# Layer 3's latent attention in a function of its own, with the quarters of its score work at other places in the order

## What was changed

`turned_attention` is cut in two: `rotary_attention` holds layer 0's instructions in the order they had, and `latent_attention` is layer 3's. A function that no stage called, `softmax_attention`, is gone. In `latent_attention` the scores of a sequence are made in two calls of two 32-row groups (steps 0 and 2) where before one call made all four; the maximum of a quarter stands one step behind its clip, with the clip of the next quarter between them; the exponentials, transposes, weighted sums, reciprocal, output projection and residual each stand one to three steps later than before. The projections ahead of the scores are moved by a step or two as well, with waits that say when `front`, their PSUM bank, is free. Arithmetic and instructions per sequence are the same; the waits, their order and the split of the scores differ.

```diff
-def turned_attention(nc, core, dram, tag, latent=False):
-    LAG = 1 if latent else 0
-    NORMALISE, TURN, PROJECT, SECOND, VARIANCE, MIX, VALUE = -15, -12, -10, -9, -8, -5, -8
-    PLACE, LAY = (-5, -4) if latent else (-3, -3)
-    EXP, TURN_P, WEIGH, DIVIDE, OUT = 1 + LAG, 2 + LAG, 7 + LAG, 8 + LAG, 9 + LAG
-    FORWARD, D = 3, OUT // NS
+def latent_attention(nc, core, dram, tag):
+    NORMALISE, TURN, PROJECT, DOWN, UP, LAY = -15, -12, -11, -8, -6, -5
+    CLIP, TOP, EXP, TURN_P, WEIGH, DIVIDE, OUT, RESIDUAL = 1, 2, 3, 4, 9, 10, 11, 12
+    FORWARD, D = 3, RESIDUAL // NS
...
 # POOL
-                    if latent and real(b):
-                        need(pool, "clipped", b, 4, c + 1)
-                        at = slice(4 * c, 4 * c + 4)
+                    now, k = quad(b, c, CLIP)
+                    if now:
+                        at = slice(4 * k, 4 * k + 4)
+                        need(pool, "clipped", now, 4, k + 1)
                         pool.tensor_tensor(probs[:, at, :], probs[:, at, :], spread(w["decay"][:, :], 1, 4), ALU.mult)\
                             .then_inc(s["decayed"], 1)
...
 # DVE, for c in range(NS)
                     done = item(b, c, DIVIDE)
                     if done:
                         divide(chain, done)
-                        now, k = quad(b, c, 1)
-                        if now:
-                            maxima(now, k)
-                        nxt = item(b, c, LAY)
-                        if nxt:
-                            lay_keys(nxt)
-                        if real(b):
-                            clip(b, c)
+                    nxt = item(b, c, LAY)
+                    if nxt:
+                        lay_keys(nxt)
+                    now, k = quad(b, c, CLIP)
+                    if now:
+                        clip(now, k)
+                    now, k = quad(b, c, TOP)
+                    if now:
+                        maxima(now, k)
-                    done = item(b, c, OUT)
+                    done = item(b, c, RESIDUAL)
                     if done:
                         residual(chain, done)
...
 # PE
-            def scoring_wide(b):
-                need(pe, "q_ready", b)
-                need(pe, "k_ready", b)
-                need(pe, "clipped", b, 4, 0)
-                for g in range(4):
-                    rows = slice(g * SLOT, (g + 1) * SLOT)
-                    last = mm(scores[g // 2][:, g % 2, :], q[b[1] % U][rows, :], kblk[b[1] % 2][rows, :, :].rearrange("p h t -> p (h t)"))
-                last.then_inc(s["scores_done"], 2)
+            def scoring(b, p):
+                need(pe, "q_ready", b)
+                need(pe, "k_ready", b)
+                need(pe, "clipped", b, 4, 2 * p + 2 - 4)
+                for a in range(2):
+                    rows = slice((2 * p + a) * SLOT, (2 * p + a + 1) * SLOT)
+                    last = mm(scores[p][:, a, :], q[b[1] % U][rows, :], kblk[b[1] % 2][rows, :, :].rearrange("p h t -> p (h t)"))
+                last.then_inc(s["scores_done"], 1)
...
+            def front_free(b):
+                need(pe, "k_ready", b)
+                need(pe, "v_ready", b)
...
-                    if real(b) and latent and c == 0:
-                        scoring_wide(b)
+                    if real(b) and c % 2 == 0:
+                        scoring(b, c // 2)
```

More of the change, by code:

```diff
@@ new lines, in rotary_attention, with count, number, back @@
+        s |= {n: st.sem(n) for n in ("mixed_ready", "sq_ready", "var_ready", "hrstd_ready", "mix_step", "placed_ready")}
+        n_loads = 16 * (len(names) + 1)
+        block = ctx.enter_context(nc.Block())
+        def count(b, per=1, extra=1):
+            i, at = b
+            return at * per + extra if i is None else i * (U * per) + (at * per + extra)
+        def number(b):
+            return count(b, 1, 0)
+        def back(b, d):
+            return (b[0], b[1] - d)
+        def real(b):
+            return b[0] is not None or 0 <= b[1] < batch
@@ new lines, in need, with item, quad @@
+        def need(eng, sem, b, per=1, extra=1):
+            if b[0] is not None:
+                eng.wait_ge(s[sem], count(b, per, extra))
+            elif count(b, per, extra) > 0:
+                eng.wait_ge(s[sem], min(count(b, per, extra), per * batch))
+        def item(b, c, slot):
+            d, at = divmod(slot, NS)
+            return back(b, d) if at == c and real(back(b, d)) else None
+        def quad(b, c, slot):
+            d, k = divmod(c - slot, NS)
+            return (back(b, -d), k) if real(back(b, -d)) else (None, None)
@@ new lines, in walk @@
+        def walk(eng, body, first, last):
+            for n in range(-FORWARD, 2 * U):
+                body((None, n), first)
+            with eng.Fori(0, (batch - 2 * U) // U - 1) as i:
+                links = None
+                for u in range(U):
+                    links = body((i, 2 * U + u), links)
+                if links is not None:
+                    links.close()
+            for n in range(batch - U, batch + D + 1):
+                body((None, n), last)
+        @block.sync
@@ new lines, in _, with normalise, body @@
+        def _(sp):
+            for n in names:
+                sp.dma_start(w[n][tuple((slice(None) for _ in dram[n].shape))], dram[n]).then_inc(s["loaded"], 16)
+            sp.dma_start(mask_f[:, :], dram["causal"]).then_inc(s["loaded"], 16)
+            sp.wait_ge(s["loaded"], n_loads)
+        @block.gpsimd
+        def _(pool):
+            pool.wait_ge(s["loaded"], n_loads)
+            pool.wait_ge(s["consts"], 1)
+            def normalise(b):
+                n, e = (number(b), b[1] % 2)
+                need(pool, "xt_done", b, 1, -1)
+                pool.tensor_tensor(xn[e][:, :], core.x[:, n, :], core.rstd[:, n, :].broadcast_to([P, P]), ALU.mult).then_inc(s["pool_step"], 1)
+                need(pool, "pool_step", b)
+                pool.tensor_tensor(xn[e][:, :], xn[e][:, :], core.nmr[:, n, :].broadcast_to([P, P]), ALU.add).then_inc(s["xn_ready"], 1)
+            def body(b, _):
+                for c in range(NS):
+                    nxt = item(b, c, NORMALISE)
+                    if nxt:
+                        normalise(nxt)
+                    nxt = item(b, c, MIX)
+                    if nxt:
+                        e = nxt[1] % 2
+                        flat = mixed[e][:, :, :, :].rearrange("p a h f -> p (a h) f")
+                        need(pool, "mixed_ready", nxt)
+                        need(pool, "hrstd_ready", nxt)
+                        pool.tensor_tensor(flat, flat, spread(hrstd[e][:, :], 2, HD), ALU.mult).then_inc(s["mix_step"], 1)
+                        need(pool, "mix_step", nxt)
+                        need(pool, "placed_done", nxt, 1, -1)
+                        pool.tensor_tensor(placed[e][:, :, :, :], mixed[e][:, :, :, :], spread(shift[:, :, :], 2, HEADS), ALU.add).then_inc(s["placed_ready"], 1)
+                    nxt = item(b, c, VARIANCE)
+                    if nxt:
+                        e = nxt[1] % 2
+                        need(pool, "var_ready", nxt)
+                        need(pool, "mix_step", nxt, 1, -1)
+                        pool.tensor_tensor(hrstd[e][:, :], hvar[e][:, :], minus_half[:, :], ALU.pow).then_inc(s["hrstd_ready"], 1)
+            normalise((None, 0))
+            walk(pool, body, None, None)
@@ new lines, in _, with maxima, divide, residual @@
+        @block.vector
+        def _(dve):
+            once = Chain(dve, s["first_step"])
+            for r in range(U):
+                once.link(dve.memset(v[r][:, :, :], 0.0))
+            dve.wait_ge(s["loaded"], n_loads)
+            dve.memset(minus_half[:, :], -0.5)
+            dve.tensor_copy(ident_b[:, :], core.ident[:, :])
+            dve.tensor_copy(causal_b[:, :], mask_f[:, :])
+            gb = W("gb")[:, :].rearrange("p (s a f) -> p s a f", s=2, a=2)
+            cos, sin = (w["rope"][:, 0:HD], w["rope"][:, HD:2 * HD])
+            once.link(dve.tensor_tensor(gain_a[:, :, :], gb[:, 0, :, :], spread(cos, 1, 2), ALU.mult))
+            once.link(dve.tensor_tensor(shift[:, :, :], gb[:, 1, :, :], spread(cos, 1, 2), ALU.mult))
+            for lo, odd in ((0, 1), (HD // 2, 0)):
+                half = slice(lo, lo + HD // 2)
+                once.link(dve.tensor_tensor(gain_b[:, :, half], gb[:, 0, :, odd:HD:2], spread(sin[:, half], 1, 2), ALU.mult))
+                once.link(dve.tensor_tensor(swapped_beta[:, :, half], gb[:, 1, :, odd:HD:2], spread(sin[:, half], 1, 2), ALU.mult))
+            once.link(dve.tensor_tensor(shift[:, :, :], shift[:, :, :], swapped_beta[:, :, :], ALU.add))
+            for table in (gain_a, gain_b, shift):
+                once.link(dve.tensor_scalar(table[:, 0, :], table[:, 0, :], q_scale, None, ALU.mult))
+            groups = W("w_ab")[:, :].rearrange("p (h f) -> p h f", f=HD)
+            once.link(dve.tensor_reduce(w_mean[:, :], groups, AX.X, ALU.add))
```

(217 more changed lines are left out.)

791 lines of the change are left out of this document (86 added, 705 removed).

## The computation

```python
def _L3_attn_ref(x, Wq, Wk, Wv, Wo, W_down_kv, W_up_k, W_up_v):   # 16 heads of 8
    q, k, v = x @ Wq, x @ Wk, x @ Wv
    latent_kv = (k + v) @ W_down_kv
    k_rec, v_rec = latent_kv @ W_up_k, latent_kv @ W_up_v
    scores = einsum('bhqd,bhkd->bhqk', heads(q), heads(k_rec)) * scale
    scores = clip(scores, -1e4, 1e4) * decay
    attn = softmax(clip(scores, -1e4, 1e4), axis=-1)
    out = einsum('bhqk,bhkd->bhqd', attn, heads(v_rec))
    return out @ Wo

x = x + _L3_attn_ref(layernorm(x), ...)
```

## Where the time went without the edit

| what | us |
|---|---|
| time before, median of 3 runs (10078.87 to 10091.33) | 10089.55 |
| the profiled execution: its own time | 10094.42 |
| the profiled execution: its span | 10092.6 |
| PE busy in the span | 7097.1 (70%) |
| DVE busy in the span | 6291.5 (62%) |
| ACT busy in the span | 4060.0 (40%) |
| POOL busy in the span | 2101.9 (21%) |
| layer 3's attention: first to last clip (start times) | 7168.9 to 8036.6 |

### One profiled run, no edit

One profiled execution on the slowest core, in us unless ns is written; L12 is line 12 of the kernel. 1 busy time (PEld: TensorE's weight loads), 2 busy tenths in 40 slices (PEclk: granted clock), 3 DMA queues, 4 the chain that ended last, 5 costly groups with the idle time before them and its releaser, 6 DMA issues. The chain is left out here.

```text
span 10092.6 us, 171257 instructions
## 1 busy us (share of the span) xinstructions
PE 7097.1 (70%) x53370; PEld 4812.9 (48%) x53433; DVE 6291.5 (62%) x16011; ACT 4060.0 (40%) x11071; POOL 2101.9 (21%) x2888
## 2 busy tenths in 40 slices
PE   6989998997545559853340006777676678879999
PEld 4657775665434447621210004665444467745554
DVE  6765555665666668858758884774455544356565
ACT  5855553332333334432150002776555544422222
POOL 6852220000000002200006660552244300000000
PEclk9989998998555559976665555778777788889999
DMA  1000000000000000000030001000000000000000
GB/s 31 0 8 14 13 13 18 0 0 2 0 0 0 0 11 8 8 2 0 8 105 0 0 0 37 0 0 4 3 0 0 14 0 0 0 21 1 0 0 17
DMA packets 107220, 86.17 MB, mean 9 GB/s; under 512 B 31946, under 2 KB 95888, under 8 KB 105872
## 3 DMA queue, kind: packets, MB, share of 16 engines
q1 hardware_dynamic: 106670, 80.72, 2.7%
q10 hardware_dynamic: 290, 2.59, 0.1%
HBM read 56.53 MB, written 22.54 MB: 8 GB/s over the span
## 5 line engine op out<-in xcount | busy, mean ns | idle before, releaser
L2456 ACT ACTIVATE L_ffn_act<-L_ffn_g 128x512 f32<-128x512 f32 x608 | 363.1, 597 | 1366.5 <-PE L_ffn_u L2523 1343.9
L2356 DVE TENSOR_TENSOR L_ffn_hid<-L_ffn_act,L_ffn_u 128x512 f32<-128x512 f32 x576 | 396.2, 688 | 589.4 <-ACT L_ffn_act L2456 548.5
L2521 PE MATMUL L_ffn_g<-L_ffn_xT,L_ffn_w_g 128*128 128x512 f32 x1344 | 696.1, 600 | 0.9 <-ACT L_ffn_xT L2434 0.9
L2479 PEld LDWEIGHTS L_ffn_y<-L_ffn_w_d,L_ffn_hid 128*128 128x128 f32 x4864 | 604.8, 191 | 184.1 <-issue 112.3
L2479 PE MATMUL L_ffn_y<-L_ffn_w_d,L_ffn_hid 128*128 128x128 f32 x4864 | 676.0, 282 | 18.0 <-DVE L_ffn_hid L2358 16.2
L3827 PE MATMUL L_attn_out_y<-L_attn_out_w_o,L_attn_out_ot 128*128 128x128 f32 x128 | 50.9, 502 | 894.2 <-ACT L_attn_out_ot L3816 894.2
L2523 PE MATMUL L_ffn_u<-L_ffn_xT,L_ffn_w_u 128*128 128x512 f32 x1216 | 621.9, 593 | 0.0
L969 POOL TENSOR_TENSOR L_xattn_xn<-x_all,rstd_all 128x128 f32 (+1 forms) x64 | 25.6, 400 | 2202.1 <-ACT L_xattn_keys L1073 2202.1
L3827 PEld LDWEIGHTS L_attn_out_y<-L_attn_out_w_o,L_attn_out_ot 128*128 128x128 f32 x128 | 32.0, 310 | 910.1 <-ACT L_attn_out_ot L3816 895.9
L1978 ACT ACTIVATE L_attn_E<-L_attn_turned 128x512 f32<-128x512 f32 x512 | 308.8, 603 | 351.1 <-PE L_attn_turned L2054 350.7
L2358 DVE TENSOR_TENSOR L_ffn_hid<-L_ffn_hid,L_ffn_wb 128x512 f32<-128x512 f32 x576 | 396.4, 688 | 64.6
(11 more groups left out here) (645 smaller groups left out, 19344.6 us busy)
## 6 DMA issues: line engine op xcount, KB each, us to landing
L_xattn_kraw<-in_ctx_slots SPq DMA_DIRECT2D x64, 77.0 KB, 2.3
L_xattn_vmain<-in_ctx SPq DMA_DIRECT2D x128, 32.0 KB
L_xattn_vrest<-in_ctx SPq DMA_DIRECT2D x256, 6.5 KB
L_xattn_rzd<-L_xattn_rz SPq DMA_DIRECT2D x64, 64.0 KB, 1.9
L_attn_scratch_q<-L_attn_in_conv_q SPq DMA_DIRECT2D x16, 256.0 KB, 2.3
L_attn_scratch_k<-L_attn_in_conv_k SPq DMA_DIRECT2D x16, 256.0 KB, 2.8
L_attn_scratch_v<-L_attn_in_conv_v SPq DMA_DIRECT2D x16, 256.0 KB, 3.1
L_attn_rec_k<-L_attn_scratch_k SPq DMA_DIRECT2D x1, 4096.0 KB
```

The lines of the kernel that those rows point to most:

```text
L2356: chain.link(dve.tensor_tensor(hid[j][:, :], act_t[j][:, :], up[j][:, :], ALU.mult))
L2456: act.activation(act_t[j][:, :], gp[j][:, :], ACT.Silu).then_inc(s["act_ready"], 1)
L2479: last = pe.matmul(yp[:, t, :], hid[j][:, t * P:(t + 1) * P], w["w_d"][:, k, :], start=(k == 0 and t == 0), stop=(gated and k == NCHK - 1) ...
L2521: last = pe.matmul(gp[j][:, :], w["w_g"][:, k, :], xT[p][:, :], start=True, stop=True)
```

## Timing with the edit

The kernel now needs 2.6% less time.

The changed kernel takes 9826.32 us (median of 4 runs, 9819.81 to 9829.28) against 10090.44 us for the kernel before (10078.87 to 10091.95): a ratio of 0.974, with a 95% interval of 0.9723 to 0.9757, or 264 us less. The forecast was 9,880 us with 9,810 to 9,950 as its range.

What follows compares the result with a forecast made beforehand. DVE's order of work was taken to bound layer 3's attention: 8.1 + 0.3 + 1.9 = 10.3 us a sequence, about 220 us less over 64, minus some 10 us drain. Forecast 9,880 us, range 9,810 to 9,950.

Steps and rivals of the forecast that it cites:

- The order on DVE sets the pace: Layer 3's attention: DVE's order of work, with two waits, sets the 13.75 us a sequence, while no engine is full.
- a clip and a maximum hide the 1.27 us decay: Layer 3, DVE: about 1.3 us of other quarters' work covers POOL's decay, shrinking that wait from 2.8 to some 0.3 us.
- The wait for the weighted sums mostly stays: Layer 3, DVE before the reciprocal: about 4 us of other work beside a 5.5 to 6.5 us chain leaves 1.9 us.
- DVE's own work: Layer 3's attention: DVE is busy 8.1 us a sequence, and the change removes none of it.
- The sum: Layer 3, a sequence: 8.1 us work plus waits of 0.3 and 1.9 us make 10.3 us, 3.4 us less.
- The drain: A longer drain takes some 10 us off the gain of about 220 us over 64 sequences.
- PE pays for the split: Layer 3's scores on PE: two pairs of 1.13 us at clock 1.00 against one 2.09 us block at 0.75.
- that fits if the clock rises: Layer 3, PE: the split's cost fits under 10.3 us if the clock rises, otherwise the weighted-sum wait lengthens.
- The split opens the gate for the scores: Layer 3, PE: scores for the first pair can start once half of the previous sequence is clipped; no size given.
- The engines' fixed orders could lock the quarters one behind the other: Layer 3: each quarter's clip-to-transpose chain locks at low clock, 14.3 us a sequence, 10,125 us; slower given 0.04.

## Afterwards

### Why the prediction was right

The main cause of the 264 us: two waits of DVE were cut in every sequence of layer 3, the one for POOL's decay (2.8 us to 0.2) and the one for the weighted sums (2.6 us to 1.3), and with PE's gaps closed its clock went from 0.75 to 1.00. A sequence went from 13.75 to 9.39 us. Runs on the kernel before tell the parts. With the clip put ahead of the maximum alone, the first wait went and the stretch from first to last clip fell from 867.7 to 721.9 us (146 us). With the scores split and the weighted sums put ahead of the transpose of x, and nothing else, the second wait went and it fell to 718.6 us (149 us). With all three moves it fell to 600.9 us, as in the changed kernel (597.1 us); the two halves together give a little less than their sum.

- *The order on DVE sets the pace, its work stays the same, and a clip and a maximum hide the 1.27 us decay.* Right for the decay: the wait left is 0.2 us a sequence where 0.3 was forecast. The order on DVE is half of the story: alone it brought the 146 us.
- *The wait for the weighted sums mostly stays, 1.9 us.* This term was mis-sized. It measured 1.29 us a sequence. The chain beside DVE's other work (exponentials, transposes, projection, sums) was reckoned at 5.5 to 6.5 us, with 1.55 us for the first half of the sums as at the low clock. In a sequence of the changed kernel it took 5.1 us, from the end of a maximum at 7405.20 us to the reciprocal at 7410.32, with 1.08 us for that half at a granted clock of 1.00; DVE was occupied otherwise for 3.8 us of it, which had been put at about 4.
- *DVE's own work, 8.1 us a sequence.* It came out as 7.6 us (406.28 us for 53.25 sequences). 0.31 us of the difference is the copy of the statistics, whose row fell from 0.48 to 0.17 us: what the sum took for work held a wait for POOL (see the last section). The rest was not followed up.
- *The sum.* Forecast 8.1 + 0.3 + 1.9 = 10.3 us, measured 7.6 + 0.2 + 1.3 = 9.1 us and 0.3 us of small gaps. Over 64 sequences that is 58 us less than forecast, and why the time came out 54 us below the forecast, near the low end of its range. The drain, put at some 10 us, measured 10.1 us (from the last clip to the end of the span).
- *PE pays for the split, and that fits if the clock rises.* Right, and this was the side on which the forecast stayed cautious: PE is busy 8.8 us a sequence at 1.00, less than the 9.6 us at 0.75, though the scores in it grew from 2.09 to 2.25 us. Over the stretch from first to last clip the clock rose as PE's idle share fell: 0.75 with 31% idle before, 0.82 with 25% in the changed kernel with the split undone, 0.99 with 7% in the changed kernel. The Trainium skill, "TensorE: Matmul & The Clock Gate", section "What's actually happening", has it that "the default state is throttled, and activity releases the throttle"; these stretches agree, 0.75 to 0.99 as PE's idle time shrank. One run shows a price of the clock: with the split and the clip order but the sums left in their place, a sequence took 9.8 to 10.0 us where the sums ran at full clock and 10.8 to 12.2 us where they did not. It does not set the time alone: the two halves of the change took nearly the same stretch (721.9 and 718.6 us) at 0.84 and 0.92. How much of the 264 us is the clock was not run by itself.
- *The split opens the gate for the scores.* True, but alone it was worth nothing: with the split alone the stretch went from 867.7 to 909.2 us. PE then waited up to 4.0 us at the next item of its list, the transpose of x, which needs DVE's laying of the keys, and the sums stood behind that instead. In the changed kernel the split is needed all the same: with it alone undone there, the time rose to 10011.71 us, as PE waited 2.9 us a sequence for the last clip and the reciprocal 3.3 us for the sums. The forecast did not see that the split pays only when the next gate ahead of the sums is opened too: by laying the keys a step earlier, as the changed kernel does, or by putting the sums ahead of the transpose of x.
- *The engines' fixed orders could lock the quarters one behind the other, 10,125 us.* This did not happen to the changed kernel. The kernel before with the split alone took 10130.83 us, by the related route just told.

### What to carry to other kernels

When two engines with fixed lists wait for each other, look at which item stands *ahead of* the awaited work in the other engine's list, and what that item waits for: here weighted sums whose inputs were ready stood behind scores, or a transpose, that hung on a late DVE item. Taking one such gate away can move the wait to the next gated item, so one part of a reordering, tried alone, can show nothing and still be needed. Where a second engine works between two instructions of the first, put other work of the first between them that is as long as the second's.

### What the runs showed of the hardware

The DVE row of the 128 x 2 copy of the statistics grew from 0.17 to 0.48 us or 0.56 us when it started during a decay on POOL, and ended with it. Timelines of the kernel before, of the kernel before with all three moves, and of the changed kernel:

```profile
7611.60 1.27 POOL L1812 TENSOR_TENSOR L_attn_probs<-L_attn_probs,L_attn_decay_s 128x512 f32<-128x512 f32 x1 [0.47 <-DVE L_attn_probs L1882]
...
7612.42 0.48 DVE L153 COPY stat_all<-L_attn_mv 128x2 f32 x1
```

```profile
7498.79 1.27 POOL L1812 TENSOR_TENSOR L_attn_probs<-L_attn_probs,L_attn_decay_s 128x512 f32<-128x512 f32 x1
...
7499.52 0.56 DVE L153 COPY stat_all<-L_attn_mv 128x2 f32 x1
```

```profile
7404.69 2.50 POOL L1537 TENSOR_TENSOR L_attn_probs<-L_attn_probs,L_attn_decay_s 128x512 f32<-128x512 f32 x2 [0.51 <-DVE L_attn_probs L1576]
...
7407.56 0.17 DVE L153 COPY stat_all<-L_attn_mv 128x2 f32 x1
...
7408.52 1.29 POOL L1537 TENSOR_TENSOR L_attn_probs<-L_attn_probs,L_attn_decay_s 128x512 f32<-128x512 f32 x1 [1.33 <-DVE L_attn_probs L1576]
```

In the first two the decay ends at 7612.87 and 7500.06 us and the copy at 7612.90 and 7500.08; in the changed kernel POOL is idle during the copy. Clips and maxima beside a decay keep their 0.68 us (673 to 693 ns over all of them in the changed kernel). The Trainium skill, "SBUF — State Buffer", section "Who interferes with whom", states that a DVE instruction in a two-port mode and one of GpSimd take a shared pair of ports in turn, "Whoever issues first gets the shared pair for the whole instruction", and names copies and `tensor_scalar` among those that can take it, under conditions on their operands, and reductions among those that, on Trainium2, do not. The copy and the maxima agree; the clips, a `tensor_scalar` read out of PSUM, showed no wait. A busy row can thus hide a wait.
